# A four-layer transformer sandwich on one core: a turned half a unit sooner, later cumulative sums, a norm and weight loads in pieces, and unread products

## The edit

The parts: (a) in the gated layer the high half of the next tile is written at unit 8 instead of 9, and the low half at unit 9 instead of 10; (b) a table load that serves both Exp and Ln is written ahead of the softplus guest, and the guests of the cumulative sums ("CS", "rows", with the second gates) come two or three units later, while some constant rows of GpSimd move; (c) the norm of the last gated tile is done in steps 2 to 4 of the power layer instead of steps 0 and 1, its four pieces one by one; (d) the experts' weights are loaded as 7 + 7 DMAs in steps 2 to 15 instead of 1 + 7 in steps 1 to 8; (e) every unit of the first power step makes one product more, which the next one overwrites.

```diff
-    EXPERTS, EARLY = 8, (NB - 2) * TC
+    EXPERTS, EARLY = 7, (NB - 2) * TC
...
             for t in STEPS:
-                if t == 1:
+                if t == 2:
                     sp.wait_ge(gated.s_down, ADDED)
-                    sp.dma_start(wi[:], dram["L1_ffn_experts_inter"].rearrange("e d f -> d e f")).then_inc(s_w, 16)
-                if 2 <= t < EXPERTS + 1:
-                    sp.dma_start(wo[:, t - 2, :, :], dram["L1_ffn_experts_out"][t - 2].rearrange("(c f) d -> f c d", f=P))\
+                if 2 <= t < EXPERTS + 2:
+                    sp.dma_start(wi[:, t - 2, :], dram["L1_ffn_experts_inter"][t - 2]).then_inc(s_w, 16)
+                if EXPERTS + 2 <= t < 2 * EXPERTS + 2:
+                    e = t - EXPERTS - 2
+                    sp.dma_start(wo[:, e, :, :], dram["L1_ffn_experts_out"][e].rearrange("(c f) d -> f c d", f=P))\
                         .then_inc(s_w, 16)
...
                 act.wait_ge(free["V"], EARLY_CS)
+                act.preload_act_table_set("natural_log_exp_and_others")
                 act.activation(gl[:], gx[:], ACT.Abs).then_inc(s_ge, 1)
...
-                for _ in range(AGAIN if t >= NB - 2 else 0):
+                for _ in range(AGAIN if t >= NB - 2 else t == 0):
                     pe.matmul(decay_ps[:, n % 2, :], cstb[:, 0:P], late, start=True, stop=True)
...
-                    if q == 9 and has(t + 1):
+                    if q == 8 and has(t + 1):
                         turned(act, t + 1)
...
-        def norm_apply(dve, t):
+        def norm_apply(dve, t, pieces=range(TB)):
             a = acc[:, (EX - 1) % 3, :, :]
-            lk = Link(dve, s_l, 3 * TB, t).skip_to(2 * TB)
+            lk = Link(dve, s_l, 3 * TB, t).skip_to(2 * TB + pieces.start)
             dve.wait_ge(s_rs, t + 1)
             lk(*[dve.tensor_scalar(tmp[:, c, :], a[:, c, :], mv[:, c, 0:1], rs[:, c:c + 1],
-                                   ALU.subtract, ALU.mult) for c in range(TB)])
+                                   ALU.subtract, ALU.mult) for c in pieces])
+            if pieces.stop < TB:
+                return
             xt = X[:, t * TB:t * TB + TB, :]
             dve.tensor_tensor(xt, xt, tmp[:], ALU.add).then_inc(s_res, 1)
...
-                norm_apply(dve, NBLK - 1)
+                norm_apply(dve, NBLK - 1, range(k - 4, k - 3))
...
-                    if q == 10 and has(t + 1):
+                    if q == 9 and has(t + 1):
                         in_low(dve, t + 1)
...
-                                    (6, 9): guest("fixed", 3), (6, 10): guest("fixed", 4), (6, 11): guest("fixed", 5),
-                                    (6, 12): guest("root", 1), (6, 14): guest("fixed", 6), (7, 0): guest("norm0", 1),
+                                    (6, 11): guest("fixed", 3), (6, 12): guest("root", 1), (6, 13): guest("fixed", 4),
+                                    (6, 15): guest("fixed", 5), (6, 16): guest("fixed", 6), (7, 0): guest("norm0", 1),
...
-                power.gpsimd(pool, {(0, 6): lambda: gated.drain_gpsimd(pool, 1)})
+                power.gpsimd(pool, {(2, 6): lambda: gated.drain_gpsimd(pool, 1)})
...
-                                   (7, 8): guest("softplus", 0), (7, 11): guest("CS", 0), (7, 14): guest("CS", 1)})
+                                   (7, 8): guest("softplus", 0), (7, 13): guest("CS", 0), (7, 16): guest("CS", 1)})
...
-                                   (7, 11): rows_and_gates, (7, 14): guest("rows", 1)})
+                                   (7, 14): rows_and_gates, (7, 17): guest("rows", 1)})
                 gated.drain_vector(dve, 0)
                 power.vector(dve, {(0, 0): lambda: gated.drain_vector(dve, 1), (0, 1): lambda: gated.drain_vector(dve, 2),
-                                   (0, 4): lambda: gated.drain_vector(dve, 3), (1, 1): lambda: gated.drain_vector(dve, 4)})
+                                   (2, 3): lambda: gated.drain_vector(dve, 3), (3, 1): lambda: gated.drain_vector(dve, 4),
+                                   (3, 3): lambda: gated.drain_vector(dve, 5), (3, 6): lambda: gated.drain_vector(dve, 6),
+                                   (4, 2): lambda: gated.drain_vector(dve, 7)})
...
-                                  (7, 10): guest("CS", 0), (7, 12): guest("CS", 1)})
+                                  (7, 12): guest("CS", 0), (7, 15): guest("CS", 1)})
```

More of the change, by code:

```diff
@@ L1019, in sync @@
             sp.wait_ge(s_stored, 16 * NB)
-            sp.wait_ge(s_w, 16 * EXPERTS)
+            sp.wait_ge(s_w, 32 * EXPERTS)
         def fixed_rows(pool, k):
```

## The program it belongs to

```python
# second half of layer 0: RMS norm, attention, then a gated mixture of experts
h2 = rmsnorm(X, norm2_w).reshape(B * S, d)
logits = h2 @ router_w                     # 8 experts, the best 2 weighted
shared = swiglu(h2, sh_gate, sh_up, sh_down)
gate = jnp.einsum('td,edf->etf', h2, e_gate)
up = jnp.einsum('td,edf->etf', h2, e_up)
eout = jnp.einsum('etf,efd->etd', jax.nn.silu(gate) * up, e_down)
...
# first half of layer 1: power attention with decays ("power")
qkvgr = jnp.einsum('btc,oc->bto', x, W)
log_g = jax.nn.log_sigmoid(qkvgr[..., 3 * C:])
log_G = jnp.cumsum(log_g, axis=1).transpose(0, 2, 1)
S = jnp.einsum('bhtd,bhsd->bhts', Q, K)
Tm = DEG * jnp.log(jnp.abs(S) + EPS) + jnp.log(scale)
Z = Tm + log_G[..., :, None] - log_G[..., None, :]      # masked, exp, P @ V, divided by the sum
...
# second half of layer 1: a mixture of 7 experts with a capacity (experts_inter, experts_out)
```

## Baseline

| what | before |
|---|---|
| time, median of 3 | 1226.0 us (1224.3 to 1228.86) |
| time of the profiled execution | 1234.57 us |
| its span, first to last instruction | 1232.7 us |
| PE busy | 1114.3 us, 90% |
| DVE busy | 991.0 us, 80% |
| ACT busy | 854.8 us, 69% |
| POOL busy | 662.2 us, 54% |
| mean granted TensorE clock | 0.963 |

### Its profile

The page is one execution under the profiler, slowest core; times in us unless marked ns, Lnnn a source line. Parts: engine busy times, 40 slices in busy tenths (PEclk is TensorE's granted clock), DMA queues, the critical chain, the costliest instruction groups (busy, mean ns, idle before and its releaser), DMA issues. The chain is left out here.

```text
span 1232.7 us, 33441 instructions
## 1 busy us (share of the span) xinstructions
PE 1114.3 (90%) x11739; PEld 632.8 (51%) x11739; DVE 991.0 (80%) x2703; ACT 854.8 (69%) x1831; POOL 662.2 (54%) x695
## 2 busy tenths in 40 slices
PE   5899999999999998999999989889999999748865
PEld 2344444444444444666666656545666665434552
DVE  4899999999898996788888899678999998771213
ACT  1688888888888888665655555677999998642214
POOL 3244344455333321665655676467888887635653
PEclk9999999999999999999999999978999999958998
DMA  4111111111111110000000000021112111041117
GB/s 119 33 39 39 40 40 42 37 38 42 40 42 39 39 33 7 2 1 2 2 1 2 1 2 19 13 75 46 43 55 56 36 39 35 14 147 35 46 42 204
DMA packets 83363, 48.91 MB, mean 40 GB/s; under 512 B 17335, under 2 KB 80256, under 8 KB 83200
## 3 DMA queue, kind: packets, MB, share of 16 engines
q1 hardware_dynamic: 80720, 42.62, 13.1%
q0 software_dynamic: 1792, 3.70, 1.1%
q10 hardware_dynamic: 688, 0.46, 0.1%
HBM read 16.52 MB, written 10.26 MB: 22 GB/s over the span
## 5 line engine op out<-in xcount | busy, mean ns | idle before, releaser
L627 DVE TENSOR_REDUCE mxsS<-scoreS 128x2 f32<-128x512 f32 x512 | 328.6, 684 | 40.0 <-PE scoreS L766 35.0
L515 ACT ACTIVATE PTS<-stS 128x512 f32<-128x512 f32 x512 | 283.3, 591 | 54.3 <-PE stS L770 54.0
L2011 POOL TENSOR_TENSOR ghid<-gprod,ghid 128x512 f16<-128x512 f32 x144 | 165.7, 1160 | 142.3 <-ACT ghid L2141 141.1
L766 PE MATMUL scoreS<-QK 31*128 31x256 f16 x1024 | 172.0, 279 | 26.9 <-DVE mxsS L627 11.6
L971 POOL TENSOR_TENSOR PTP<-PTP,EP 128x512 f32<-128x512 f32 x128 | 163.1, 1285 | 52.6 <-ACT PTP L1196 52.6
L770 PE MATMUL stS<-QK 32*128 32x256 f16 x1024 | 168.4, 275 | 1.3 <-ACT PTS L515 1.3
L691 PE MATMUL pvS<-PTS,Vx 128*32 128x256 f32 x2048 | 137.9, 387 | 0.5
L2141 ACT ACTIVATE ghid<-gprod 128x512 f16<-128x512 f32 x144 | 90.0, 625 | 66.5 <-DVE gprod L2298 66.4
L1369 DVE TENSOR_SCALAR AP<-score_psP 128x768 int32<-128x768 int32 x128 | 121.5, 949 | 12.9 <-PE score_psP L1525 12.3
L766 PEld LDWEIGHTS scoreS<-QK 31*128 31x128 f16 x1024 | 53.8, 93 | 147.7 <-DVE mxsS L627 92.1
L2154 ACT ACTIVATE gsg<-gate_ps 128x512 f32<-128x512 f32 x144 | 84.7, 589 | 60.3 <-PE gate_ps L2088 60.0
(11 more groups left out here) (342 smaller groups left out, 2236.1 us busy)
## 6 DMA issues: line engine op xcount, KB each, us to landing
QK<-HLS SPq DMA_DIRECT2D x384, 32.0 KB, 1.9
QK<-HLP SPq DMA_DIRECT2D x192, 32.0 KB, 1.9
expert_outputs<-tzero SPq DMA_DIRECT2D x8, 512.0 KB
cgot<-expert_outputs SPq DMA_DIRECT2D x16, 256.0 KB, 5.1
tokens<-XB SPq DMA_DIRECT2D x16, 128.0 KB, 2.7
out_dram<-X SPq DMA_DIRECT2D x8, 256.0 KB, 2.3
wi<-L_ffn_experts_inter_dram SPq DMA_DIRECT2D x1, 1792.0 KB, 7.8
wo<-n_L_ffn_experts_out_dram SPq DMA_DIRECT2D x7, 256.0 KB, 3.2
```

The costliest lines, as they stand in the source:

```text
L515: act.activation(PT[:, n % NPT, :], st_ps[:, (NS * t + n) % 3, :], ACT.Exp, scale=SCALE).then_inc(s_exp, 1)
L627: dve.tensor_reduce(mxs[:, u // 4, :, at], score_ps[:, n % 2, :].rearrange("p (c s) -> p c s", c=TC), AX.X, ALU.max).then_inc(s_max, 1)
L766: scored = pe.matmul(score_ps[:, k, cols], QK[part, new, g, 0, rows], QK[part, new, g, 1, :], start=True, stop=True)
L2011: pool.tensor_tensor(hid[:, n // FC % NHID, 1, c, :], prod[:, n % NPROD, :], hid[:, n // FC % NHID, 0, c, :], ALU.subtract).then_inc(s_hid, 1)
```

## Timing with the edit

The kernel needs nearly the same time, 0.34% less.

| | before | after |
|---|---|---|
| time, median | 1227.08 us (20 runs) | 1222.3 us (20 runs) |
| ratio to before, 95% interval | | 0.9966 (0.9951 to 0.9981) |
| profiled execution: time, span | 1234.57, 1232.7 us | 1220.48, 1218.7 us |
| granted TensorE clock, mean | 0.963 | 0.969 |

A forecast was written before the change was run, and what follows sets the result against it. TensorE was taken to bound the gated layer and to share the limit with VectorE in the power layer. Gains of 6.5, 2 and 3 us summed to 11.5 us: 1226 to about 1215 us, range 1207 to 1223 us.

The forecast's parts named there:

- the turned halves: Gated layer: made one unit sooner, the low half ends TensorE's wait of 1.3 us a tile, 6.5 us over five tiles.
- the 2 us around softplus: Last gated tile: one table load fewer and later cumulative sums shorten TensorE's 4.4 us stall; net gain 2 us.
- the norm in pieces and the unread products: Power layer: the drain's norm in pieces in steps 3 and 4, and eight unread products keeping TensorE busier, gain 3 us.
- new stalls: Around softplus: the second sum waits for gates made one unit before, and decays' spreads land nearer the first power unit; 2 us back.
- the decays' spreads: Head of the power layer: they land nearer the first power unit, part of the 2 us given back.
- shorter stalls: Power layer, steps 3 and 4: the norm's pieces cost the same VectorE work with less stalling, part of the 3 us gain.
- The weights: Loading of the experts' weights: claimed not to be on the path, with no gain counted.

## Looking back

### Why the prediction was wrong

The forecast was 1215 us, from 1207 to 1223; the time is 1222.3 us. It lies in the range, but the change gained 4.2 us (ratio 0.9966, 0.9951 to 0.9981) and not 11.5, less than the 0.5% to which a chance of 0.77 was given. The direction was right, the sum was not. Of its three terms the 6.5 us for the turned halves gave nothing, the 2 us around softplus gave 3.6, and the 3 us for the norm in pieces and the unread products gave nothing that the runs resolve.

**The turned halves: the step that failed.** The forecast took TensorE to bound the gated layer and booked its wait for the low half of the next tile, 1.3 us a tile and 6.5 us in all, at full length, as if VectorE, which ends that wait, had time to spare. It also read TensorE as busier than it was: 19.6 us or more in five of the ten stretches of 20 us from 560 to 760 us, and 16.6 to 19.2 in the others. Measured with this part alone, the kernel took 1.0021 times before (1.0001 to 1.0042): no gain, rather a small loss. A tile of 18 units took 37.5 us in the mean, before and after. VectorE had next to no time to spare. In a tile of before it waited for TensorE only 0.9 us, but 1.4 us for a silu and 1.27 us for a root by GpSimd, and the change left these two. In addition, two small VectorE instructions of the routing were now held up behind GpSimd's subtractions, 1.09 and 0.99 us instead of 0.18 each, with one short where one had been long: 1.1 us more a tile, which ate up the rest. VectorE then waited for TensorE no more, and TensorE for VectorE's product and the silu: from 576 to 800 us 6.1 us, 2.0 before.

The mean of 37.5 us hides this. The first tile, where one of the two instructions was still short, shortened to 36.1 us; the four behind it, with both long, took 37.7 to 38.1. In the profile of a kernel with the same gated layer the instruction was long in the first tile too, 1.19 instead of 0.18 us, and the tile took 37.0 us. What the sooner halves would give without the long instructions and with the root where it was, no run shows for more than that first tile; VectorE's 37.8 us less these 1.1 give 36.7 us, an estimate, or 0.8 us a tile and not 1.3.

What each tile paid for is shown by kernels that take away the root's wait, by making GpSimd compute it one unit sooner. On the changed kernel this shortened a tile from 37.5 to 36.1 us and the time from 0.9966 to 0.9903 of before; the two routing instructions were back at 0.18 us, so this run removes both causes at once. On the kernel before, with the halves where they were, it shortened a tile to 36.3 us and the time to 0.9922 (0.9899 to 0.9944), and TensorE's wait for the half all but went with it, from 5.0 to 0.3 us in four tiles. The forecast had the wait's last releaser right (the low half, made by VectorE) and did not ask why VectorE was late with it. It had stood 1.27 us for the root, and applied the norm, 2.6 us of it, behind that.

The Trainium skill, SBUF — State Buffer, section "Who interferes with whom", says that VectorE and GpSimd share one pair of ports under an exclusive lock, and that a VectorE instruction with two inputs in SBUF contends with a GpSimd one that reads SBUF. The trace agrees: the held 128x32 product of two SBUF tiles took 0.99 us and ended 0.04 us behind GpSimd's subtraction. The other held instruction reads one tile only; it ended 0.04 us behind a subtraction as well. That the ports are the cause was not tested by itself, for either.

**Softplus and the sums: right in kind, too small.** The forecast was a gain of 4.2 us less 2 us of new stalls, net 2. With this part alone the kernel took 0.9971 of before (0.9955 to 0.9988), 3.6 us less. One of the two new stalls came, 1.23 us at the second cumulative sum; the other, for the decays' spreads at the head of the power layer, didn't. This part is the main cause of the measured gain: 3.6 of about 4 us. It also moved constant rows of GpSimd in tile 6, a term that the forecast put at nothing: in the profile of this part alone that tile was 2.4 us shorter, and the stretch from tile 7 to the power layer 3.4 us. The Trainium skill, ScalarE: Activation LUTs, section "Table sets: the hidden batching unit", says that one set has both exp and ln. The trace agrees: one load of 1.28 us serves Abs, Exp and Ln here, where there had been one before Exp and one before Ln.

**The norm in pieces and the unread products: right for steps 0 and 1, wrong for the sum.** The forecast was 3 us, with pieces "behind shorter stalls". Steps 0 and 1 of the power layer did shorten by 9.7 us in the profile, at a granted clock of 1.00 where it had fallen to 0.50 (the levels are 2.4 and 1.2 GHz). But steps 2 to 4 grew by 8.1 us. Of this, 3.1 us are step 2, where the norm's statistics stand in one block and hold back the absolutes for 2.0 us, and 4.6 us are step 4, where the last piece and the addition stand together and hold them back for 1.5 us. Each time TensorE waited 1.6 us, and the clock then fell, to 0.81 at 836 and to 0.60 at 876 us. Step 3, with the three pieces that stand alone, grew by 0.4 us at full clock: there the forecast's shorter stalls were right. With the norm put back whole in steps 0 and 1 the kernel took 0.9960 of before, against 0.9966 with the pieces: the move was worth nothing. Without the unread products it took 0.9970: their worth is below what these runs resolve.

**The weights.** The forecast said that they aren't on the path. No run took them alone. With the norm put back and the weights loaded as in the change, in steps 2 to 15, the power layer from step 2 on took as long as before (225 us, within 0.1), so they cost nothing there.

### What to carry to other kernels

A wait of the busiest engine is worth its length only if the engine that ends it has time to spare; follow the releaser back to where it stood itself before you book the wait, and move that. Time that looks busy can be waiting: compare the same small instruction between two traces. Work moved out of a stall into a full stretch can cost there what it cost before, in delay and in clock; single pieces of 0.3 to 0.8 us cost 0.4 us together here, and blocks of 1.5 to 2 us cost 3.1 and 4.6. What it would give to cut the statistics and the last addition as small was not tried.

### What the runs showed of the hardware

In the changed kernel TensorE stood for 1.60 and 1.62 us in steps 2 and 4 of the power layer, and its granted clock fell behind both stalls, to 0.81 and 0.60 in the stretches of 5 us there. A stall of 1.23 us in the gated layer was followed by no fall. The loss was larger than the stall: steps 2 and 4 grew by 3.1 and 4.6 us. Steps 0 and 1, the same work up to eight short products, took 30.1 us at clock 1.00 and 42.5 us with the clock at 0.50 for most of it.

Small VectorE instructions of 0.18 us took 0.8 to 1.2 us when they met a GpSimd instruction, and which of them did so changed with a shift of under 1 us in the order: before it was one a tile (0.81 us), after it two. Starts 0.01 us apart went with different outcomes: where VectorE's instruction and GpSimd's both began at 552.08 us, VectorE's took 0.18 us and GpSimd's about 1.20 instead of 1.16; where GpSimd's began at 549.37 and VectorE's at 549.38 us, VectorE's took 1.19 us.
